# Routed attention: weighted sums with the probabilities moving, and denominators from the exponentials

**Trace summary.** How to read it: one execution, slowest core, us unless ns; L and a number is a source line. 1 busy time by engine, 2 the same in 40 slices (tenths; PEclk the granted TensorE clock), 3 DMA queues, 4 the chain that set the end, 5 groups by cost and what they waited for, 6 DMA issues and landing times. The chain is left out here.

```text
span 5156.4 us, 66430 instructions
## 1 busy us (share of the span) xinstructions
PE 4218.5 (82%) x18848; PEld 2908.0 (56%) x18913; DVE 3564.1 (69%) x5612; ACT 2571.9 (50%) x5063; POOL 1295.6 (25%) x1071
## 2 busy tenths in 40 slices
PE   2699997778785968999999999999999986776259
PEld 1233333777555954555656555555556566776258
DVE  5899996444433428888888888888988873444733
ACT  2667665444224745555555555555555543442025
POOL 1277774111272011111111100111111001111543
PEclk9899998777777977776777776777777776776579
DMA  1000001000112220000000000000000002100222
GB/s 40 0 0 0 0 0 60 23 26 24 43 61 60 68 63 5 9 9 5 9 9 9 9 6 8 9 9 5 9 9 9 3 3 75 31 24 26 72 84 68
DMA packets 146444, 126.81 MB, mean 25 GB/s; under 512 B 20138, under 2 KB 129595, under 8 KB 145476
## 3 DMA queue, kind: packets, MB, share of 16 engines
q1 hardware_dynamic: 132388, 94.04, 6.1%
q0 software_dynamic: 13824, 29.98, 1.9%
HBM read 77.47 MB, written 47.01 MB: 24 GB/s over the span
## 5 line engine op out<-in xcount | busy, mean ns | idle before, releaser
L2095 DVE COPY_PREDICATED at_tab<-at_bit,at_tab 128x1040 f32<-128x1040 int16 (+5 forms) x384 | 838.7, 2184 | 36.7
L1878 PEld LDWEIGHTS at_pz<-at_va,at_prt 128*128 128x128 f32 x2048 | 439.9, 330 | 112.3 <-issue 95.5
L480 POOL TENSOR_TENSOR sc_drive<-sc_num,sc_wx 128x1024 f32<-128x1024 f32 x128 | 457.0, 3571 | 179.5 <-DVE sc_wx L499 111.3
L1878 PE MATMUL at_pz<-at_va,at_prt 128*128 128x9 f32 x2048 | 445.7, 362 | 21.0 <-issue 12.6
L1934 ACT ACTIVATE at_vint<-at_pa,at_cols 128x512 int32<-128x512 f32 x256 | 174.4, 687 | 366.0 <-PE at_pa L1817 364.0
L915 DVE SCALAR_TENSOR_TENSOR m_cm<-m_pq,m_dm 128x512 f32<-128x512 f32 x128 | 88.5, 691 | 327.8 <-ACT m_dm L785 191.3
L1808 PE MATMUL at_pa<-at_qz,at_kf 32*128 32x512 f32 x512 | 292.3, 1028 | 25.1 <-ACT at_th L1926 24.9
L504 DVE TENSOR_TENSOR_SCAN sc_h<-sc_decay,sc_drive 128x1024 f32<-128x1024 f32 x128 | 291.8, 2280 | 5.5 <-POOL sc_drive L480 5.5
L1763 POOL TENSOR_TENSOR at_xb<-at_x_in,at_bo 128x512 f32<-128x512 f32 x16 | 40.6, 2539 | 956.2 <-DVEq L2076 956.1
L1817 PEld LDWEIGHTS at_pa<-at_tri,at_th 128*128 128x128 f32 x2048 | 246.8, 194 | 58.9 <-issue 30.2
L1981 ACT ACTIVATE at_pr<-at_at,at_mx 128x128 f32<-128x128 f32 x1024 | 270.9, 415 | 15.7 <-DVEq L2082 9.0
(11 more groups left out here) (315 smaller groups left out, 8971.4 us busy)
## 6 DMA issues: line engine op xcount, KB each, us to landing
f_xr<-xs SPq DMA_DIRECT2D x76, 129.0 KB, 2.0
f_xr<-xs SPq DMA_DIRECT2D x140, 64.0 KB, 1.7
ys<-f_yo SPq DMA_DIRECT2D x136, 64.0 KB, 1.6
m_c_in<-in_ctx SPq DMA_DIRECT2D x32, 256.0 KB, 3.4
x<-m_xo SPq DMA_DIRECT2D x32, 256.0 KB, 2.2
r_x_in<-x SPq DMA_DIRECT2D x32, 256.0 KB, 2.6
W_wt<-in_l0f_cat SPq DMA_DIRECT2D x1, 4624.0 KB
W_wt<-in_l1f_cat SPq DMA_DIRECT2D x1, 4624.0 KB
```

The costliest lines, as they stand in the source:

```text
L480: pool.tensor_tensor(drive[:, s], num[:, s], wx[:, s], ALU.mult).then_inc(drive_done, 1)
L1878: sums = pe.matmul(pz[:, h * (AD + 1):(h + 1) * (AD + 1)], prt[:, h, :], va[:, before[2], before[1], h, :], start=True, stop=True)
L2095: dve.copy_predicated(tab[:, c, :, 0:n], bit[:, k % 2, :, 0:n], tab[:, c, :, 1 << k:W])
```

**Timings so far.**

| | before |
|---|---|
| time, median of 3 | 5181.11 us (5170.9 to 5184.77) |
| profiled execution | 5158.15 us, span 5156.4 us |
| TensorE busy | 4218.5 us (82%) |
| VectorE busy | 3564.1 us (69%) |
| ScalarE busy | 2571.9 us (50%) |
| granted TensorE clock, mean | 0.776 |

**Reference program.**

```python
q, k, v = (split_heads(x @ W + b) for W, b in ((Wq, bq), (Wk, bk), (Wv, bv)))
attn_logits = jnp.einsum('hbsd,hbtd->hbst', q, k) * scale
attn_logits = attn_logits + _cope(q, attn_logits, pos_emb)   # positions from cumulated gates
attn = jax.nn.softmax(attn_logits, axis=-1)
out = jnp.einsum('hbst,hbtd->hbsd', attn, v)
out = out.transpose(2, 1, 0, 3).reshape(S, B, D_MODEL)
return out @ Wo + bo
```

**Change tried.** The weighted sums swap their operands: the values are the weights, 32 columns wide (8 of one head, zeros elsewhere), and the transposed probabilities move, so that four heads accumulate into one 32-partition group of the output, which comes out transposed. The denominators come from the exponentials' accumulated sums. VectorE inverts them, ScalarE spreads them over the head's eight columns, TensorE transposes that, ScalarE copies the sums out, and VectorE multiplies the two. The transpose of the output and its copy go; the wo product moves ahead of the tables. The copy of the table's first column moves from VectorE to ScalarE, and the values are added in four instructions instead of one.

```diff
@@ -1627,7 +1627,7 @@
         qz = ph.sb("qz", [D, 2, HG, GT])
         kf = ph.sb("kf", [D, 2, GT])
         kz = ph.sb("kz", [D, 2, HG, GT])
-        va = ph.sb("va", [P, 2, T, AH, AD + 1])
+        va = ph.sb("va", [P, 2, T, AH, HG * AD])
         th = ph.sb("th", [P, AH, P])
         vint = ph.sb("vint", [P, AH, P], I32)
         place = ph.sb("place", [P, AH, P])
@@ -1638,8 +1638,10 @@
         mx = ph.sb("mx", [P, 2, AH])
         pr = ph.sb("pr", [P, 2, AH, P])
         prt = ph.sb("prt", [P, AH, P])
-        rec = ph.sb("rec", [P, AH])
-        o = ph.sb("o", [P, D])
+        sums = ph.sb("sums", [P, 2, AH])
+        o = ph.sb("o", [D, P])
+        inv = ph.sb("inv", [P, AH])
+        rec = ph.sb("rec", [P, D])
         ot = ph.sb("ot", [D, P])
         xo = ph.sb("xo", [P, 2, T, D])
         pa, at = ph.psum("pa", [P, 2, HG * P]), ph.psum("at", [P, AH, P])
@@ -1647,10 +1649,10 @@
         x_loaded = [ph.sem("x_loaded0"), ph.sem("x_loaded1")]
         y_loaded = [ph.sem("y_loaded0"), ph.sem("y_loaded1")]
         stored = [ph.sem("stored0"), ph.sem("stored1")]
-        s = ph.sems("w_loaded", "w_ready", "x_used", "y_used", "xb_done", "stats_done", "rstd_done", "normed", "m_ready", "m_kept",
+        s = ph.sems("w_loaded", "w_ready", "va_clear", "x_used", "y_used", "xb_done", "stats_done", "rstd_done", "normed", "m_ready", "m_kept",
                     "v_added", "a_ready", "a_used", "tanh_done", "kept", "rounded", "th_used", "sh_done",
                     "low_ready", "place_done", "routed", "mixed", "at_ready",
-                    "max_done", "exp_done", "o_ready", "o_done", "ot_ready", "ot_kept", "wo_ready", "added")
+                    "max_done", "exp_done", "o_ready", "inv_ready", "rec_ready", "o_kept", "o_done", "wo_ready", "added")
         src, dst = column_groups(x), column_groups(out)
         block = ph.block()
         loads = [(wq[:, :], w["wq"]), (wk[:, :], w["wk"]), (wv[:, :], w["wv"]), (wo[:, :], w["wo"]),
@@ -1734,8 +1736,8 @@
         @block.gpsimd
         def _(pool):
             pool.sem_inc(s["xb_done"], 2)
-            pool.memset(va[:, :, :, :, :].rearrange("p j t h d -> p (j t h) d")[:, :, AD:AD + 1], 1.0)
-            pool.drain()
+            pool.memset(va[:, :, :, :, :].rearrange("p j t h d -> p (j t h d)"), 0.0)
+            pool.drain().then_inc(s["va_clear"], 1)
             pool.wait_ge(s["w_loaded"], 16 * len(loads))
 
             def gather(g, gs):
@@ -1860,12 +1862,9 @@
                     positions(nxt, use_of("t", here, nxt, after))
                 if oldest:
                     pe.wait_ge(s["o_done"], count(oldest, 1))
-                    pe.transpose(pz[:, 0:P], o[:, :], const["ident"]).then_inc(s["ot_ready"], 1)
+                    pe.matmul(pz[:, P:2 * P], ot[:, :], wo[:, :], start=True, stop=True).then_inc(s["wo_ready"], 1)
                 if nxt:
                     tables(nxt, use_of("t", here, nxt, after))
-                if oldest:
-                    pe.wait_ge(s["ot_kept"], count(oldest, 1))
-                    pe.matmul(pz[:, P:2 * P], ot[:, :], wo[:, :], start=True, stop=True).then_inc(s["wo_ready"], 1)
                 if after:
                     gates(after, use_of("k", here, nxt, after))
                 if before:
@@ -1874,10 +1873,14 @@
 
                     pe.wait_ge(s["added"], count(before, 1))
                     pe.wait_ge(s["v_added"], before[0] + 2)
-                    for h in range(AH):
-                        sums = pe.matmul(pz[:, h * (AD + 1):(h + 1) * (AD + 1)], prt[:, h, :],
-                                         va[:, before[2], before[1], h, :], start=True, stop=True)
-                    sums.then_inc(s["o_ready"], 1)
+                    pe.wait_ge(s["rec_ready"], count(before, 1))
+                    pe.matmul(pz[:, P:2 * P], rec[:, :], const["ident"], start=True, stop=True)
+                    for h in range(HG):
+                        for n in range(NG):
+                            out_t = pe.matmul(pz[n * 32:n * 32 + 32, 0:P], va[:, before[2], before[1], n * HG + h, :],
+                                              prt[:, n * HG + h, :], start=(h == 0), stop=(h == HG - 1),
+                                              skip_group_check=True)
+                    out_t.then_inc(s["o_ready"], 1)
                 if last:
                     base = use_of("z", here, nxt, after)
                     c = last[1] % 2
@@ -1941,6 +1944,8 @@
                     act.wait_ge(s["a_ready"], base + (NG + n + 1))
                     act.activation(tab[:, c[1] % 2, n * HG:(n + 1) * HG, 1:W],
                                    pa[:, n % 2].rearrange("p (h q) -> p h q", h=HG), ACT.Copy).then_inc(s["a_used"], 1)
+                act.drain()
+                act.activation(tab[:, c[1] % 2, :, 0:1], tab[:, c[1] % 2, :, 1:2], ACT.Copy)
                 act.drain().then_inc(s["kept"], 1)
 
             def shift(c):
@@ -1965,20 +1970,27 @@
                     act.drain().then_inc(s["place_done"], 1)
                 if nxt:
                     positions(nxt, use_of("t", here, nxt, after))
-                if oldest:
-                    act.wait_ge(s["ot_ready"], count(oldest, 1))
-                    act.activation(ot[:, :], pz[:, 0:P], ACT.Copy).then_inc(s["ot_kept"], 1)
+                if before:
+                    act.wait_ge(s["inv_ready"], count(before, 1))
+                    act.activation(rec[:, :].rearrange("p (h d) -> p h d", h=AH),
+                                   inv[:, :].rearrange("p (h o) -> p h o", o=1).broadcast_to((P, AH, AD)),
+                                   ACT.Copy).then_inc(s["rec_ready"], 1)
                 if nxt:
                     tables(nxt, use_of("t", here, nxt, after))
                 if after:
                     gates(after, use_of("k", here, nxt, after))
                 if nxt:
                     shift(nxt)
+                if before:
+                    act.wait_ge(s["o_ready"], count(before, 2))
+                    act.wait_ge(s["o_done"], count(before, 0)) if not isinstance(before[0], int) or count(before, 0) else None
+                    act.activation(o[:, :], pz[:, 0:P], ACT.Copy).then_inc(s["o_kept"], 1)
                 if last:
                     c = last[1] % 2
                     act.wait_ge(s["max_done"], count(last, 1))
                     for h in range(AH):
-                        exps = act.activation(pr[:, c, h, :], at[:, h, :], ACT.Exp, bias=mx[:, c, h:h + 1])
+                        exps = act.activation(pr[:, c, h, :], at[:, h, :], ACT.Exp, bias=mx[:, c, h:h + 1],
+                                              accum_out=sums[:, c, h:h + 1])
                     exps.then_inc(s["exp_done"], 1)
                     base = use_of("z", here, nxt, after)
 
@@ -2030,9 +2042,12 @@
                     dve.sem_inc(s["x_used"], 1)
                 if k == 3:
                     dve.wait_ge(s["m_ready"], g * 4 + 4)
-                    dve.tensor_tensor(va[:, gs].rearrange("p t h d -> p (t h) d")[:, :, 0:AD],
-                                      pm[:, :].rearrange("p (k d) -> p k d", d=AD),
-                                      bv[:, :, :].rearrange("p t (h d) -> p (t h) d", h=AH), ALU.add)
+                    dve.wait_ge(s["va_clear"], 1)
+                    for h in range(HG):
+                        dve.tensor_tensor(
+                            va[:, gs].rearrange("p t (n h) d -> p h (t n) d", h=HG)[:, h, :, h * AD:(h + 1) * AD],
+                            pm[:, :].rearrange("p (n h d) -> p h n d", h=HG, d=AD)[:, h],
+                            bv[:, :, :].rearrange("p t (n h d) -> p h (t n) d", h=HG, d=AD)[:, h], ALU.add)
                     dve.drain().then_inc(s["v_added"], 1)
 
             def round_gates(c):
@@ -2057,13 +2072,16 @@
 
             def divide(c):
 
-                dve.wait_ge(s["o_ready"], count(c, 2))
-                got = pz[:, 0:AH * (AD + 1)].rearrange("p (h d) -> p h d", h=AH)
-                dve.reciprocal(rec[:, :], got[:, :, AD])
-                dve.drain()
-                dve.tensor_tensor(o[:, :].rearrange("p (h d) -> p h d", h=AH), got[:, :, 0:AD],
-                                  rec[:, :].rearrange("p (h o) -> p h o", o=1).broadcast_to((P, AH, AD)), ALU.mult)
+                dve.wait_ge(s["o_kept"], count(c, 1))
+                dve.tensor_tensor(ot[:, :], pz[:, P:2 * P], o[:, :], ALU.mult)
                 dve.drain().then_inc(s["o_done"], 1)
+
+            def inverse(c):
+
+                dve.wait_ge(s["exp_done"], count(c, 1))
+                dve.wait_ge(s["o_ready"], count(c, 1))
+                dve.reciprocal(inv[:, :], sums[:, c[1] % 2, :])
+                dve.drain().then_inc(s["inv_ready"], 1)
 
             def finish(c):
 
@@ -2087,7 +2105,6 @@
                 if here:
                     c = here[1] % 2
                     dve.wait_ge(s["kept"], count(here, 1))
-                    dve.tensor_copy(tab[:, c, :, 0:1], tab[:, c, :, 1:2])
                     bits(c, NB)
```

(2 more changed lines are left out.)

**Predicted.** The loop through TensorE and ScalarE was taken to set the pace. Copy 0.4 plus exponentials 2.4 made 2.8 us a column, some 180 us over 64 columns; less a part for the clock, +129 us: 5310 us, range 5140 to 5490.

**After the run.** Run time went up by 0.64%.

The changed kernel takes 5207.83 us (median of 5, 5202.75 to 5217.5) against 5175.58 us before: a ratio of 1.0064, 95% interval 1.0046 to 1.0082. It is slower by 32 us, in the direction of the forecast, with a quarter of the forecast size. The profiled execution took 5212.34 us, its span is 5210.5 us.

The account below looks back on a forecast made before the run.

Parts of the forecast that it names:

- the direction of the forecast: Whole kernel: slower, chance 0.7, against faster 0.2 and same 0.1; likeliest +129 us.
- Shorter weighted sums save almost nothing, since the exponentials end last: TensorE's sums, 7.00 us a column, run beside ScalarE's exponentials; shortened alone, TensorE would wait for the exponentials.
- TensorE is at work almost throughout: Routed-attention stage: TensorE is nearly always busy, while VectorE has slack, having waited 86.5 us for matmuls.
- The four column groups overlap: New sums on TensorE overlap and end before the copy wants them; otherwise 4 to 5 us a column, about 5480 us.
- Each exponential must end before the next: ScalarE's sixteen exponentials, each taking its sum, no longer overlap if so: 16 x 0.15 = 2.4 us a column.
- The copy ahead of the exponentials: ScalarE's output copy now precedes the exponentials: 0.28 us by the old copy, some 0.4 us a column with the handover.
- The wo product takes the place of a transpose: On TensorE the wo product replaces a transpose: about even.
- A part comes back by the clock: A dense TensorE may get its clock back earlier, so a part of some 180 us is taken off, giving +129 us.

**Why the prediction had the direction and not the size.**

The main cause of the measured 32 us: the exponentials, which stand on the loop that sets the pace, grew by the reading of their sums, from 4.23 to 5.68 us a column. With that reading alone taken out of the changed kernel (its denominators are then ones) the time was 5117.35 us, 90 us less than the changed kernel's 5207.83 us and 1.05% below the kernel before. The weighted sums, which the change made 5 us shorter, were not on that loop. The step of the prediction that failed is the price of the reading: 2.4 us a column, 154 us in all, where 1.45 us, 93 us in all, was measured. A second term, the wo product counted as even, hid a gain that shows only where the sums aren't read.

- *Shorter weighted sums save almost nothing, since the exponentials end last.* Right. They fell from 7.00 to 1.94 us a column, and TensorE now waits 6.4 us a column for the exponentials. With half of the sums' matmuls taken out of the kernel before, 3.4 us a column, the time fell by 0.22%, 14 us. (That TensorE is at work almost throughout, which the forecast adds, doesn't stand in the rows it names; in the changed stage of the kernel before it was busy for 2043.57 of 2190 us.)
- *The four column groups overlap.* Right. All 32 records took 1.94 us at a granted clock of 0.50, half of the full one; the positions' 32 records, which also move 128 columns but use the whole array, took 3.89 us at 1.00. So does the Trainium skill have it ("TensorEngine Tiling (Array Packing)", Tiling Modes): four tiles of 32 columns, which work independently. The trace agrees: 1.94 us at half the clock is a quarter of the positions' clock cycles.
- *Each exponential must end before the next: 0.15 us more apiece, 2.4 us a column.* This step failed. An exponential with its reading starts 0.342 us after the last one instead of 0.250: 0.09 us more, because the exponentials, 0.41 us long, go on overlapping and only a short instruction is put between them. Sixteen of them with the last reading take 5.68 us instead of 4.23, so 1.45 us. (The forecast had also divided the 4.23 us by sixteen, which gave 0.264 us for the distance.)
- *The copy ahead of the exponentials: 0.4 us.* Mis-sized as well: the exponentials start 0.24 us later behind the shift (0.35 instead of 0.11). With the copy moved behind them the kernel took 5192.46 us, about 15 us less.
- *The wo product takes the place of a transpose: about even.* This holds only together with the reading. Before, TensorE transposed the output behind the positions and ran the product between the last table and the first gate, where it took 0.63 us as a mean (0.80 us where the granted clock was 0.50, 0.49 us where it was 1.00). In the changed kernel it takes the transpose's place, at 1.00, for 0.39 us, and nothing stands ahead of the gates. That stretch fell from 4.50 to 3.77 us. In the kernel before, which doesn't read sums, the product moved there and the transpose and its copy left out gave 66 us (5165.94 to 5100.42). In the changed kernel, with the product alone put back behind the tables, the time stayed where it was within the noise (5215.39 us, a ratio of 1.0089 against 1.0064 with overlapping intervals).
- *A part comes back by the clock.* Not shown. The forecast took off 51 us on that account, 0.8 us a column, without a sum behind it. The stretch from the transposes to the end of the positions is 0.25 us shorter, at a granted clock of 0.844 against 0.834, which isn't clear of the scatter between columns (a standard error of 0.18 us).

The sum was 2.8 us of cost and 0.8 us given back, for 64 columns 129 us. Measured as means of the traces it is 1.69 us of cost (1.45 and 0.24) and 0.96 us given back, 0.73 us a column, which is 47 us for 64 columns. The two profiled executions are 54 us apart, the medians 32 us.

What stays open: the price of the reading and the place of the product depend on each other. As ratios to the kernel before:

| | product behind the tables | product ahead of the tables |
|---|---|---|
| sums not read | 1 (the kernel before) | 0.9876 (the kernel before with the straight product), 0.9895 (the changed kernel without the reading) |
| sums read | 1.0081 (the kernel before with the reading), 1.0089 (the changed kernel with the product put back) | 1.0064 (the changed kernel) |

So the reading costs 40 us where the product stands behind the tables and 90 us where it stands ahead, and the straight product, with what goes along with it, gives 66 us without the reading and nothing that can be told from noise with it. Where an edit gave less than its own stretch of the column says, another stretch had changed, at another granted clock: with the reading put alone into the kernel before, the rest of the loop gets 0.86 us shorter; with the product put back, the gates start 0.49 us later and the stretches before and after are shorter by as much. The clock rises to full 4.4 to 5.1 us behind the transposes' start, as means of the traces; what moves that point wasn't tried. Nor were the move of the first table copy to ScalarE and the values' four additions run by themselves. And each trace is one execution: the kernel before took from 5147 to 5193 us in the executions compared here, so some tenths of a microsecond a column can be chance.

**What to carry to other kernels.**

Before an operation is made shorter, look at what runs beside it and ends just as late: here 0.3 us parted the sums' end from the transposes, so a saving of 5 us was worth at most some tenths, while 1.45 us put into the other branch cost 40 to 90 us over 64 columns. A sum that comes with an activation isn't free: count its reading for each instruction on that engine, above all for short ones. And look for small work that stands between two stages that hand over to each other: in the kernel before, moving a half-microsecond product out of there and leaving out a transpose and its copy was worth 66 us, where halving the large operation gave 14 us. Then measure such parts together as well as alone: here neither part's worth was the same with the other in place.

**What the runs showed of the hardware.**

- An activation with an accumulated sum leaves two records: the activation (410 ns mean, 415 without the sum) and a reading (252 ns), which overlap; for 128 x 128 elements the pair comes every 0.342 us, against 0.250 us without.
- Weighted sums that move 9 columns kept TensorE busy for 6.98 of 7.00 us and still ran at a granted clock of 0.50. The level stayed at 0.50 through the 6.2 us of idle time in the changed kernel, too, and the transposes behind it took the same 3.77 us in both kernels.
